# The tail and the last stage by pairs of tiles, with normalisations on ScalarE and fp32 turns of the gated values

### What is the reference?

```python
x = x + mamba(ctx_1024, layernorm(x)) ; x = x + attention_and_moe(layernorm(x))   # earlier stages
x = x + _L1_xattn_ref(_layernorm(x), ctx_1024, ...)       # x_m = layernorm(x) @ softmax(energy), energy from ctx alone
x = x + _L1_ffn_ref(_layernorm(x), ...)                   # three bit_linear, D_MODEL 256, HIDDEN 1024

def _layernorm(x, axis=-1, eps=1e-05):
    m = jnp.mean(x, axis=axis, keepdims=True)
    v = jnp.var(x, axis=axis, keepdims=True)
    return (x - m) / jnp.sqrt(v + eps)

def bit_linear(x, w, b):
    gamma_x = jnp.clip(jnp.max(jnp.abs(x), axis=-1, keepdims=True), 1e-05, None)
    scale_x = 127.0 / gamma_x
    x_dq = jnp.clip(jnp.round(x * scale_x), -128.0, 127.0) / scale_x
    x_ste = x + jax.lax.stop_gradient(x_dq - x)
    gamma_w = jnp.clip(jnp.mean(jnp.abs(w)), 1e-05, None)
    w_dq = jnp.clip(jnp.round(w / gamma_w), -1.0, 1.0) * gamma_w
    w_ste = w + jax.lax.stop_gradient(w_dq - w)
    return jnp.einsum('bsd,hd->bsh', x_ste, w_ste) + b
gate = jax.nn.silu(bit_linear(x, gate_w, gate_b))
val = bit_linear(x, val_w, val_b)
return bit_linear(gate * val, out_w, out_b)
```

### What was edited?

Sums, statistics and norms go by pairs of tiles (one sequence) in place of fours, in a new interleaving on every engine. Both normalisations are ScalarE activations (scale 1/deviation, bias -mean/deviation), with eps as a bias of the square root. The input quantisation works on two tiles per call; pairs 0 and 1 come ahead of the loop, 2 and 3 in its repeats 0 and 2. The limit 1e-5 and the factor 1/127 are one operation. The gated values are rounded by one ScalarE pass, turned by TensorE as fp32 with the rounding constant still in them, and the constant is taken off in the copy out of PSUM (banks 6 and 7). The output product is in bank 5, and the last pair's store is split. In the functions that are left out only buffer and semaphore names and the tables of counts change.

```diff
...
                     .then_inc(e_back[i], 16)
-            for lo, hi in ((0, 4), (4, 6), (6, NT)):
+            for lo, hi in ((0, 4), (4, 6), (6, NT - 1), (NT - 1, NT)):
                 sp.wait_ge(f_done, hi)
...
                 put_back(n)
 
 
-            def pieces(n, k):
-                scale, rest = g_x[:, k, 2:3], rest_x[:, k:k + 1]
-                pool.wait_ge(f_xscale, n + 1)
-                high = xq[:, k, D:D + 96].rearrange("p (g c) -> p g c", c=32)
+            def pieces(n):
+                scale, rest = s_x[:, n:n + 1], rest_x[:, n % 2:n % 2 + 1]
+                pool.wait_ge(f_xscale, n // 2 + 1)
+                high = xq[:, n, D:D + 96].rearrange("p (g c) -> p g c", c=32)
...
             pool.wait_ge(f_zero, 1)
             for n in range(NT):
-                pieces(n, n % 2)
-                pool.wait_ge(f_norm, n + 1)
+                pieces(n)
+                pool.wait_ge(t_act, ACT_T[("x_n", n // 2)])
                 pool.tensor_tensor(x_tok[:, n, :], x_tok[:, n, :], bias_o[:], ALU.add).then_inc(f_base, 1)
 
...
@@ -738,17 +750,31 @@
                 act.activation(hid_mT[:, n % 2, :, :], bank(HT_BANK).rearrange("p (f t) -> p f t", f=FT), ACT.Copy).then_inc(e_hTs, 1)
 
 
-            def root2(name, c):
-                act.wait_ge(t_dve, DVE_T[(name, c)])
-                act.activation(sd[:, 4 * c:4 * c + 4], var[:, 4 * c:4 * c + 4], ACT.Sqrt).then_inc(t_act, 1)
-
-            root2("var", 0)
-            for c in range(2):
-                if c:
-                    root2("var", 1)
-                act.wait_ge(t_pe, PE_T[("x3T", c)])
-                for kd in range(KD):
-                    act.activation(x3T[:, kd, c * 512:c * 512 + 512], bank(2 * c + kd), ACT.Copy).then_inc(t_act, 1)
+            def deviation(kind, b):
+                act.wait_ge(t_dve, DVE_T[("mean" + kind, b)])
+                act.activation(sd[:, 2 * b:2 * b + 2], mv[:, 2 * b:2 * b + 2, 1], ACT.Sqrt, bias=eps_s[:]).then_inc(t_act, 1)
+
+            def normalised(dst, kind, b):
+                act.wait_ge(t_dve, DVE_T[("shift" + kind, b)])
+                for t in (2 * b, 2 * b + 1):
+                    last = act.activation(dst[:, t, :], x_tok[:, t, :], ACT.Identity, scale=rstd[:, t:t + 1], bias=shift[:, t:t + 1])
+                last.then_inc(t_act, 1)
+
+            def third_input(b):
+                act.wait_ge(t_pe, PE_T[("x3T", b)])
+                act.activation(x3T[:, :, b * S:b * S + S], bank(b).rearrange("p (k s) -> p k s", k=KD), ACT.Copy).then_inc(t_act, 1)
+
+            for b in range(B):
+                deviation("", b)
+                normalised(x_hat, "", b)
+                if b:
+                    third_input(b - 1)
+            deviation("2", 0)
+            normalised(x_n, "2", 0)
...
             def turned_x(n, k):
@@ -759,23 +785,21 @@
                 act.wait_ge(f_gv, n * 2 + 1)
                 if n >= 2:
                     act.wait_ge(f_hid, n - 1)
-                act.activation(gate_f[:, k, :], ps[:, 0:2, :].rearrange("p c t -> p (c t)"), ACT.Silu, scale=g_x[:, k, 3:4])\
+                act.activation(gate_f[:, k, :], ps[:, 0:2, :].rearrange("p c t -> p (c t)"), ACT.Silu, scale=u_x[:, 0, n:n + 1])\
                     .then_inc(f_silu, 1)
 
             def round_hidden(n, k):
                 act.wait_ge(f_hscale, n + 1)
-                act.activation(hid_r[:, k, :], hid_f[:, k, :], ACT.Identity, scale=g_h[:, k, 2:3], bias=round_s[:, 0:1])\
-                    .then_inc(f_hround, 1)
-                act.wait_ge(f_hround, n + 1)
-                act.activation(hq[:, k, :], hid_r[:, k, :], ACT.Identity, bias=round_s[:, 1:2]).then_inc(f_hq, 1)
+                if n >= 2:
+                    act.wait_ge(f_hT, n - 1)
+                act.activation(hid_r[:, k, :], hid_f[:, k, :], ACT.Identity, scale=s_h[:, k:k + 1], bias=round_s[:, 0:1]).then_inc(f_hround, 1)
 
             def turned_hidden(n, k):
                 act.wait_ge(f_hT, n + 1)
-                act.activation(hqT[:, k, :, :], ps_b(5).rearrange("p (a t) -> p a t", a=HT), ACT.Copy).then_inc(f_hTs, 1)
-
-            root2("var2", 0)
+                act.activation(hqT[:, k, :, :], ps[:, 6:8, :].rearrange("p c (a t) -> p (c a) t", t=P), ACT.Identity, bias=round_s[:, 1:2])\
+                    .then_inc(f_hTs, 1)
+
             turned_x(0, 0)
-            root2("var2", 1)
...
             narrowed(NBLK - 1, was)
 
 
-            for c in range(2):
-                pe.wait_ge(t_dve, DVE_T[("x_hat", c)])
+            def turn_third(b):
+                pe.wait_ge(t_act, ACT_T[("x_hat", b)])
                 for kd in range(KD):
-                    for t in range(4):
-                        last = pe.transpose(bank(2 * c + kd, t * P, t * P + P), x_hat[:, 4 * c + t, kd * P:kd * P + P], ident_s[:])
+                    for t in range(2):
+                        last = pe.transpose(bank(b, kd * S + t * P, kd * S + t * P + P), x_hat[:, 2 * b + t, kd * P:kd * P + P], ident_s[:])
                 last.then_inc(t_pe, 1)
-                pe.wait_ge(t_act, ACT_T[("x3T", c, 1)])
-                for b in (2 * c, 2 * c + 1):
-                    for t in range(2):
-                        for nh in range(2):
-                            a = b * S + t * P
-                            last = mm(bank(4 + b, t * S, t * S + S), x3T[:, nh, a:a + P], att1[:, nh, b, :], nh == 0, nh == 1)
-                    last.then_inc(t_pe, 1)
+
+            def attend(b):
+                pe.wait_ge(t_act, ACT_T[("x3T", b)])
+                for t in range(2):
+                    for nh in range(2):
+                        a = b * S + t * P
+                        last = mm(bank(4 + b, t * S, t * S + S), x3T[:, nh, a:a + P], att1[:, nh, b, :], nh == 0, nh == 1)
+                last.then_inc(t_pe, 1)
+
+            turn_third(0)
+            for b in range(B):
+                if b + 1 < B:
+                    turn_third(b + 1)
+                attend(b)
 
...
             def turn_x(n, k):
-                pe.wait_ge(f_ready, n + 1)
+                pe.wait_ge(f_ready, n // 2 + 1)
                 pe.wait_ge(f_piece, n * 4 + 4)
                 for i in range(KD + 1):
-                    last = pe.transpose(ps_b(4)[:, i * P:i * P + P], xq[:, k, i * P:i * P + P], ident_b[:])
+                    last = pe.transpose(ps_b(4)[:, i * P:i * P + P], xq[:, n, i * P:i * P + P], ident_b[:])
...
 
             def turn_hidden(n, k):
-                pe.wait_ge(f_hq, n + 1)
+                pe.wait_ge(f_hround, n + 1)
                 for i in range(HT):
-                    last = pe.transpose(ps_b(5)[:, i * P:i * P + P], hq[:, k, i * P:i * P + P], ident_b[:])
+                    last = pe.transpose(bank(6 + i // 4, i % 4 * P, i % 4 * P + P), hid_r[:, k, i * P:i * P + P], ident_s[:])
...
                 if n:
                     pe.wait_ge(f_done, n)
                 for i in range(HT):
-                    last = mm(bank(6, 0, D), hqT[:, k, i, :], l1_q[:, 2, i * D:i * D + D], i == 0, i == HT - 1)
+                    last = mm(bank(5, 0, D), hqT[:, k, i, :], l1_q[:, 2, i * D:i * D + D], i == 0, i == HT - 1)
                 last.then_inc(f_y, 1)
 
...
@@ -1637,94 +1650,123 @@
                     goals(n + 1)
             stored_rows(NBLK - 1)
 
-            def combine(c):
+            def combine(b):
+                dve.wait_ge(e_back[b], 16)
                 for k, done in ((0, e_acc), (1, e_sum)):
-                    for t in range(4 * c, 4 * c + 4):
-                        if k == 0:
-                            dve.wait_ge(e_back[t // 2], 16)
-                        else:
+                    for t in (2 * b, 2 * b + 1):
+                        if k == 1:
                             dve.wait_ge(e_acc, t + 1)
                         dve.scalar_tensor_tensor(out=x_tok[:, t, :], in0=y_tok[:, t, k, :], scalar=prob[:, 2 + k, t:t + 1],
                                                  in1=x_tok[:, t, :], op0=ALU.mult, op1=ALU.add).then_inc(done, 1)
 
-            dve.wait_ge(m_dve, DVE_X[("second",)])
-            dve.wait_ge(e_base, 1)
-            combine(0)
-            normalise(0)
-            combine(1)
-            normalise(1)
-
+            def measure(kind, b):
+                for t in (2 * b, 2 * b + 1):
+                    last = dve.bn_stats(stats[:, t, :], x_tok[:, t, :])
+                last.then_inc(t_dve, 1)
+                dve.wait_ge(t_dve, DVE_T[("stats" + kind, b)])
+                for t in (2 * b, 2 * b + 1):
+                    last = dve.bn_aggr(mv[:, t, :], stats[:, t, :])
+                last.then_inc(t_dve, 1)
+
+            def inverse_deviation(kind, b):
+                two = slice(2 * b, 2 * b + 2)
+                dve.wait_ge(t_act, ACT_T[("root" + kind, b)])
+                dve.reciprocal(rstd[:, two], sd[:, two]).then_inc(t_dve, 1)
+                dve.wait_ge(t_dve, DVE_T[("rstd" + kind, b)])
```

(169 more changed lines are left out.)

### What did one profiled run look like?

The page is one execution under the profiler, slowest core; times in us unless marked ns, Lnnn a source line. Parts: engine busy times, 40 slices in busy tenths (PEclk is TensorE's granted clock), DMA queues, the critical chain, the costliest instruction groups (busy, mean ns, idle before and its releaser), DMA issues.

```text
span 713.2 us, 8308 instructions
## 1 busy us (share of the span) xinstructions
PE 558.4 (78%) x2617; PEld 372.8 (52%) x2621; DVE 452.7 (63%) x833; ACT 286.9 (40%) x603; POOL 277.4 (39%) x254
## 2 busy tenths in 40 slices
PE   6665676673579999999999999406999999917784
PEld 3132122221568788788878877403666666605342
DVE  4898999999856865775676561411355222258794
ACT  4762333345345423622551455202333333301785
POOL 2145667667245434433443450073144333201120
PEclk9956999998699999999999999657999999958898
DMA  8992222231400001001000029421111111030000
GB/s 303 321 291 91 88 81 66 88 119 59 176 2 1 1 2 59 0 0 59 0 0 0 1 76 423 210 104 52 45 38 45 44 46 46 29 133 0 1 30 30
DMA packets 20460, 56.33 MB, mean 79 GB/s; under 512 B 2792, under 2 KB 12912, under 8 KB 18256
## 3 DMA queue, kind: packets, MB, share of 16 engines
q1 hardware_dynamic: 17840, 48.87, 19.7%
q0 software_dynamic: 2592, 7.11, 3.1%
HBM read 41.21 MB, written 14.76 MB: 78 GB/s over the span
## 4 chain that ended last, share of the span: by engine, by line
PE 36%; issue 22%; DVE 16%; POOL 12%; SPq 6%; DMA 4%; ACT 3%; DVEq 0%; POOLq 0%
PE ps L795 32%; POOL probs L476 5%; DVE state L1286 4%; POOL qT L469 4%; SPq L364 4%; POOL x_rows L505 2%; PE ps L1097 1%; DMA bc_all<-b_row 1%; DVE stats L1190 1%; DVE var L1197 1%; DVE g_h L1672 1%; DVE hid_f L1699 1%; SPq L365 1%; POOL kT L469 1%; PE ps L1058 1%
## 5 line engine op out<-in xcount | busy, mean ns | idle before, releaser
L795 PE MATMUL ps<-weighed,ident_s 128*128 128x512 f32 x128 | 65.7, 640 | 35.2 <-POOL weighed L450 31.9
L450 POOL TENSOR_TENSOR weighed<-state,c_row 128x1024 f32<-128x1024 f32 x30 | 70.0, 2354 | 40.1 <-PE ps L795 27.2
L795 PE MATMUL ps<-w_all,x_blk 128*128 (+1 forms) x184 | 84.3, 601 | 0.7 <-ACT x_blk L726 0.7
L476 POOL TENSOR_TENSOR probs<-probs,row_inv 128x256 f32<-128x256 f32 x64 | 52.5, 841 | 76.3 <-DVE row_inv L1371 76.3
L1286 DVE TENSOR_TENSOR_SCAN state<-decay,ps 128x1024 f32<-128x1024 f32 x32 | 71.3, 2271 | 0.0
L608 ACT ACTIVATE decay<-delta,A_neg 128x1020 f32<-128x1020 f32 x32 | 36.6, 1145 | 75.6 <-DVE state L1286 71.0
L518 POOL DMA_INDIRECT y_rows<-y_blk,goal x23 | 28.2, 1228 | 92.4 <-DVE y_blk L1623 48.9
L658 ACT ACTIVATE probs<-ps,neg_max 128x256 f32<-128x256 f32 (+1 forms) x128 | 52.0, 423 | 26.7 <-DVE neg_max L1366 26.6
L795 PEld LDWEIGHTS ps<-weighed,ident_s 128*128 128x128 f32 x128 | 23.0, 198 | 73.0 <-POOL weighed L450 51.4
L795 PE MATMUL ps<-kT,qT 128*128 128x128 f32 (+1 forms) x256 | 57.9, 350 | 2.2 <-POOL qT L469 2.2
L469 POOL TENSOR_TENSOR qT<-rope_a,rope_b 128x512 f32<-128x512 f32 x32 | 40.8, 1275 | 47.5 <-DVE rope_b L1357 47.5
(11 more groups left out here) (285 smaller groups left out, 1235.3 us busy)
## 6 DMA issues: line engine op xcount, KB each, us to landing
w_all<-in_experts SPq DMA_DIRECT2D x8, 1536.0 KB, 12.1
c_row<-bc_all SPq DMA_DIRECT2D x16, 512.0 KB, 3.6
x_rows<-blank SPq DMA_DIRECT2D x8, 903.0 KB, 10.4
wq_s<-in_wq SPq DMA_DIRECT2D x1, 2048.0 KB, 10.7
l_raw<-in_gate1T SPq DMA_DIRECT2D x2, 1024.0 KB, 12.4
wo_s<-in_wo SPq DMA_DIRECT2D x1, 2048.0 KB, 7.7
w_all<-y_rows SPq DMA_DIRECT2D x4, 512.0 KB, 5.3
x_rows<-blank SPq DMA_DIRECT2D x8, 129.0 KB, 11.5
```

Source lines behind the costliest of these rows:

```text
L450: pool.tensor_tensor(weighed[:, h, :], state[:, 2 * k + h, :], c_row[:, k, :], ALU.mult)\
L476: last = pool.tensor_tensor(part, part, row_inv[:, p % 2, 2 * q:2 * q + 2].unsqueeze(2).to_broadcast([P, 2, hi - lo]), ALU.mult)
L795: return pe.matmul(dst, lhsT, rhs, start=start, stop=stop, skip_group_check=True)
```

### How fast was the old version?

| what | value |
|---|---|
| time, median of 3 runs (lowest, highest) | 718.43 us (717.15, 720.18) |
| profiled execution: time, span | 715.08 us, 713.2 us |
| 626.00 to 633.50 us: last expert rows stored and read back | VectorE busy 0.88 us |
| 633.50 to 662.30: sums, norms, attention, first input | VectorE busy 23.42 of 28.80 us, TensorE 15.42, ScalarE 5.83, TensorE clock 0.74 |
| 662.30 to 701.00: from the first gated product to the last | VectorE busy 35.20 of 38.70 us, TensorE 31.88, ScalarE 31.85, clock 0.93 |
| 701.00 to 713.20: the last tile's rest and its store | VectorE busy 4.01, TensorE 3.73, ScalarE 5.59 |
| ScalarE's first copy of a turned, quantised input | starts at 655.49, 0.49 us |
| TensorE's three turns of one quantised input, full clock | 0.33 us in the chain that ended last |
| ScalarE's table load ahead of the first silu | starts at 659.93, 1.28 us |

### What was predicted before the run?

The prediction took VectorE to set the last stage's pace, busy 5.39 of 5.70 us a repeat, with TensorE next. Repeats 5.4 less 5.2 ahead plus 1.2 at the end made 1.4 us less, about 717.0 us, range 712.5 to 720.5.

### Faster or slower?

Change in run time: -0.61%.

The changed kernel takes 714.35 us (median of 20 runs, 712.40 to 715.65), the kernel before in the same sessions 718.53 us (20 runs, 715.28 to 720.78). The ratio is 0.9939 with a 95% interval of 0.9928 to 0.9949: 4.4 us less, between 3.7 and 5.2. The profiled execution of after took 714.49 us with a span of 712.6 us. The span of before was only 0.6 us longer, but that execution (715.08 us) was quicker than all 20 timed ones, and it was quicker in a part that the change does not touch: its last expert block was copied out at 624.73 us, that of after at 627.74. So the traces are compared from that copy to the end: 713.2 - 624.73 = 88.5 us before and 712.6 - 627.74 = 84.9 us after, 3.6 us less.

The account below looks back on a forecast made before the run.

Parts of the forecast that it names:

- The repeats gain 5.4 us, with TensorE as the next limit: Last stage, seven repeats: from 38.6 to about 33.2 us as VectorE and ScalarE are relieved; TensorE then limits at 4.95.
- its own three terms: TensorE's unimpeded repeat: input turns 0.33, products 3.67, and hidden turns about 0.9 in fp32 in place of 0.57 us.
- The two repeats with a pair to quantise: Last stage: the two repeats that still quantise a pair take VectorE 6.1 us each.
- VectorE's 3.5 us in a plain repeat: Last stage: without normalisation and with merged, paired operations, VectorE needs an estimated 3.5 us a tile.
- ScalarE's 4.0: Last stage: losing the second rounding pass, 1149 ns, ScalarE drops from 4.98 to about 4.0 us a repeat.
- The first gated product starts 5.2 us later: Ahead of the repeats: late first input copy, TensorE idle then at half clock; start near 667.5 against 662.3 us.
- The last tile and its store give 1.2 us: End: saves a 1.15 us pass and a small operation, pays 0.35 for fp32 turns and a float copy; store halved.
- The other side: half clock for longer, near 721 us: First repeats and attention by pairs: TensorE stays at half clock, some 4 us more, ending near 721 us.

### Why was the prediction right, and where it was off?

The main cause of the measured 4.4 us: one repeat of the last stage, a tile, went from 5.62 to 4.72 us, and the stretch from the first gated product to the last from 38.5 to 33.2 us, because two limits that lay side by side were lifted together. VectorE was busy 15.97 of 16.90 us in three repeats before. Right behind it stood a chain of ScalarE's two rounding passes, TensorE's turn and gate product, and ScalarE's silu, at 5.44 us a repeat. With ScalarE's second pass alone removed, by turning the gated values in fp32, the repeats stayed (38.7 us) and the kernel took 718.1 us against 719.3, ratio 0.9988 (0.9971 to 1.0006). With everything but that removal, the repeats stayed as well (38.3 us) and the kernel was slower than before, 721.4 us, ratio 1.0036 (1.0020 to 1.0051). Only both together reach TensorE's limit (busy 9.95 of 10.00 us).

The second cause, of the opposite sign: ahead of the repeats 3.7 us were given back. The new order puts ScalarE's copy of the first turned input behind all second normalisations, so TensorE sat idle for 9.1 us and then gave the first products at half clock. With the copy moved forward alone, the first gated product came 2.9 us earlier, but the repeats took 1.1 us more, as the second tile's products then ran at half clock; the kernel took 713.6 us, ratio 0.9929 (0.9906 to 0.9951). With extra products in the gap and the clock at 1.00 all through it, the first gated product came 2.2 us earlier and the kernel took 710.6 us, ratio 0.9893 (0.9876 to 0.9911). No run had both, so what they give together is not shown.

The forecast was 717.0 us, 1.4 us less than before, in a range of 712.5 to 720.5; the measured 714.35 lies in it. The gain was three times the forecast one, and the outcome, 0.61% faster, fell into the class that was given a chance of 0.32, not into the favoured one (within 0.5%, 0.55). The steps:

- *The repeats gain 5.4 us, with TensorE as the next limit.* The limit was right. The size, 5.3 us, was met by luck. The forecast put TensorE's repeat at 4.95 us (its own three terms, 0.33 for the input turns, 0.9 for the fp32 turns and 3.67 for the products, make 4.90), and seven of these are 34.7 us, a gain of 4.0, not the 33.2 us that it wrote down; nothing it named makes up the 1.5 us. With 4.0 in its place the whole sum would have been no change, 718.4 us. What brought the repeats to 33.2 us is that one took 4.72: 0.17 for the input turns, 1.00 for the eight fp32 turns, which is more than was reckoned, and 3.50 for the products. The two repeats with a pair to quantise were put at 6.1 us for VectorE and took 5.2 and 5.6, and the short repeats behind them made up for it. VectorE's 3.5 us in a plain repeat and ScalarE's 4.0 were close (6.83 and 7.64 us busy in 9.40 us, two repeats). What the forecast did not say is that the chain through ScalarE was only 0.2 us behind VectorE in each repeat; it took the second pass off as one of several savings, where it was half of a condition.
- *The first gated product starts 5.2 us later.* The mechanism was right: the copy waits for the last normalisation, and the first products run at half clock. The size was wrong, +3.7 us measured. Set against the first sum of each kernel, the forecast put the copy at 29.7 us (662 against 632.35) and it started at 28.4 (663.54 - 635.11); from there to the first gated product it put 5.5 us and the trace has 5.4. So the term that was mis-sized is the stretch of sums, norms and quantisation ahead of the copy, by 1.2 us (0.2 more is rounding: the old kernel's first gated product came at 662.5 us and was put at 662.3). A part of it is a wait that working by pairs takes away: the old kernel did two sums on the first read-back (632.35) and then waited 0.29 us for the second one, where the new one does its whole first pair on the first read-back and finds the second one there. Which of the other operations were priced too high stays open, as the forecast gave no sum for this stretch.
- *The last tile and its store give 1.2 us.* They gave 1.8. The last tile alone gave 1.20: 1.18 for the ScalarE pass and 0.18 for the small VectorE operation, less 0.48 for the longer turn and 0.09 for the longer copy, make 0.8 us. The other 0.40 was in no term: the output product took 1.46 us before, at a clock that fell to 0.50 in it, and 1.06 at full clock after. With the rounding pass in place it ran in part or wholly at half clock in both kernels (1.46 and 1.90 us), and without it at full clock in the four kernels traced (1.06). The halved store gave 0.6 us more, which was hardly counted: from the last sum's start to the end it is 3.4 us in the two kernels with one store for the last two tiles and 2.8 in the four with a store for each.

Against the forecast 1.4 us, the start that came less late gave 1.5, the last tile and its store 0.6 and an earlier read-back 0.25 (the first sum came 7.37 us after the last expert copy in place of 7.62), and the repeats took 0.1; that makes the 3.6 us of the traces.

- *The other side: half clock for longer, near 721 us.* It did not come. The clock was 0.50 from 659 to 668 us and 1.00 from 669 on. Under the attention by pairs the clock was much as before: 0.56 from 640 to 649 us and 1.00 from there to 656, where the old kernel had 0.59 and 1.00.

The Trainium skill (TensorE: Matmul & The Clock Gate, section "HAM oscillation — how this bites in real kernels") describes idle waits between bursts of products as what puts the engine back at half clock. The trace agrees: granted clock 1.00 until 657 us, TensorE idle from 655.4 to 664.5, 0.50 for the next products, and 1.00 throughout once the gap was filled.

### What carries over to other kernels?

Where one engine is busy 95% of a repeat, look at the chain of the next one before pricing a relief: here 5.62 and 5.44 us stood side by side, and either relief alone moved seven repeats by 0.2 us at most. When work is moved to another engine, check what already stands in that engine's list behind it; a 0.5 us copy that was ready to run, behind six normalisations (three pairs) of later tiles, cost TensorE a gap and its clock. To price a new order, write down both counts from the same event, such as the first sum, and check that the terms make the total: here a total was met that its own terms did not give.

### What did the runs show of the hardware that was not expected?

A VectorE operation on two elements a partition took 0.63 us where the same operation took 0.16 elsewhere. VectorE and GpSimd at that place in the changed kernel (time order):

```profile
654.67 0.16 DVE L1674 RECIPROCAL rstd<-sd 128x2 f32<-128x2 f32 x1
654.87 0.63 DVE L1676 SCALAR_TENSOR_TENSOR shift<-mv,rstd 128x2 f32<-128x2 f32 x1
```

```profile
654.76 0.72 POOL L557 TENSOR_TENSOR x_tok<-x_tok,bias_o 128x256 f32<-128x256 f32 x1
```

It has two SBUF inputs and ends at 655.50, with GpSimd's addition (655.48). Operations with one SBUF input aren't held: two BATCH_NORM_STATS2 from 656.13 on took 0.75 us beside GpSimd's next addition (656.37, 0.72 us) and 0.74 at 649.01, where GpSimd was idle. The same pair of lengths stands in the four traces with this code, twice in each (here again at 659.49), and makes about 0.9 us of VectorE's path ahead of the repeats. The Trainium skill (SBUF — State Buffer, section "Who interferes with whom") states that a VectorE instruction with two SBUF inputs contends with a GpSimd instruction that reads SBUF; the trace agrees. No run here moved the addition away, so its price in the end time is not shown.

With the copy moved forward the clock fell while TensorE was working: it was idle from 657.2 to 659.1 us, a shorter gap than in the changed kernel, resumed at a granted clock of 0.94 up to 660 us, and was at 0.50 in the next microsecond with products back to back.
